# Reordering three engines' work in the MLP phase of an adaLN transformer block

## The chip, the cores and the metric

The kernel runs on one core of one Trainium2 chip. The metric is device time in microseconds (us) for one launch that computes the whole block for all 8 batches. Engines are named as in the profile: PE (TensorE), DVE (VectorE), ACT (ScalarE), POOL (GpSimd), and SP, which here only issues DMAs.

## The reference, cut to what matters

Per batch of 512 tokens and 256 features: layer norm with a modulation, causal attention, residual; then layer norm with a modulation, an MLP with 1024 hidden features whose hidden activations are cut 2 out of 4, and again a residual.

```python
h = _layernorm(x) * (1 + ca) + sa
x = x + ga * attn(h)
h = _layernorm(x) * (1 + cb) + sb          # x - mean, over sqrt(var + 1e-5)
hid = silu(h @ w_gate) * (h @ w_up)
# in every group of 4 neighbours of hid: keep the 2 of largest magnitude
# (ties to the lower position), the other two become 0
x = x + gb * (hid_sparse @ w_down)
```

Every matmul is fp32 in quality: each operand is split into a high part and a remainder (`hi`, `lo`), and three passes are summed (hi·hi, hi·lo, lo·hi).

## The kernel before, in words

The program has two phases. The attention phase takes the first 1285 us of the span and is untouched; it leaves each batch's attention output in `attn_T` in DRAM. The MLP phase takes the rest, about 320 us.

Every engine runs a hand-written list of instructions in order, and engines meet only through semaphores; so the order of the calls in each engine's `batch(b)` is the schedule.

One batch of the MLP is 8 units (`unit_no(b, c, j)`: half c is 0 or 1, j is 0 to 3; I write (c,j)). A unit is 128 hidden features by 512 tokens; the weights are laid out so that the four units of one half hold the four neighbours of each group, which makes the 2-of-4 choice elementwise between units. One unit goes through:

- PE `gate_up`: 12 matmuls into a gate bank and an up bank of PSUM (two of each, by turns). It waits until `hid` of the unit two before is done.
- ACT `silu_of`: silu of the gate bank. DVE `hidden`: times the up bank, into `hid`. ACT `magnitude`: its absolute value, into `mag`.
- After the half's last unit, DVE `rank_part` in four parts, one behind each `hidden` of the next half: part 0 is one comparison (three units wide), part 1 two comparisons (two wide and one wide), part 2 the counting of wins (four instructions), part 3 `keep`, which masks the four `hid` units in place.
- ACT `kept_his` rounds the four masked units (kept_hi), POOL `kept_lo` subtracts (the remainder kept_lo). PE `down` then multiplies each unit with the down weights, 6 matmuls.

So half 0 of batch b is ranked under the units of half 1, and half 1 of batch b under the half 0 of batch b+1. PE runs one `down` of the batch before between two `gate_up`.

The next batch is prepared meanwhile. PE `turn_attn(b+1)` transposes the attention output behind unit (0,2). DVE `residual` (L1090) adds x to it; `statistics` (L1099) computes mean and variance, and begins with a wait of its own and has another in the middle; `pick_mods` (L1108) copies that batch's two pairs of modulation values. POOL `layernorm_scale` (L955) makes the scale and the shift in four instructions on 128x4 numbers: var_eps, neg_mean, rstd (a power of -0.5, L961), shift. ACT `normalize` (L995) applies them in four instructions; PE `turn_h` transposes the result, between `down(b-1,1,1)` and `gate_up(b,1,3)`; ACT `modulate` and `h_hi`, DVE `h_lo` finish the matmul operand of batch b+1.

The output of a batch leaves through ACT `scale_y` (y_T, when all 8 `down` are summed), PE `turn_y(b-2)` behind `gate_up(b,0,0)`, DVE `final`, and a store from SP. SP's loads of x and of the attention output for batch b+1 wait until `residual(b)` has read the buffers.

Where these stood before the change: on DVE, `residual(b+1)` came behind `keep` of the batch before (the end of half 0), then `statistics`, `pick_mods`, and only then `hidden(b,1,0)`. On POOL, `layernorm_scale(b+1)` came behind all four kept_lo of half 1 of batch b-1. On ACT, `normalize(b+1)` stood between `silu_of(b,1,0)` and `magnitude(b,1,0)`. In batch 0, `residual(1)` stands behind `hidden(0,2)` already, with no ranking beside it. The last batch prepares none.

Of the kernel before, what the change touches and what calls it, by code (L numbers as in the profile page):

```python
# [32 lines left out]
GROUP = 4  # L33
# [29 lines left out]
def wait_alone(eng, semaphore, value):  # L63

    eng.wait_ge(semaphore, value)
    eng.nop(nofuse=True)
# [761 lines left out]
def mlp_phase(nc, x, attn_T, wd_in, out, mods, shared):  # L828
# [3 lines left out]
    with ExitStack() as ctx:  # L832
# [76 lines left out]
        def unit_no(b, c, j):  # L909
            return b * UNITS + c * GROUP + j  # L910
# [37 lines left out]
        @block.gpsimd  # L948
        def _(pool):
            pool.memset(minus_half[:, :], -0.5).then_inc(constants, 1)  # L950
            pool.memset(ident[:, :], 0.0).then_inc(constants, 1)
            pool.wait_ge(constants, 2)
            pool.affine_select(out=ident[:, :], in_=ident[:, :], compare_op=ALU.not_equal, fill=1.0, base=0,
                               pattern=[[-1, P]], channel_multiplier=1).then_inc(constants, 1)

            def layernorm_scale(b):
                wait_alone(pool, stats_ready, b)
                pool.tensor_scalar(var_eps[:, :], mv[:, :, 1], LN_EPS, 1.0, ALU.add, ALU.mult).then_inc(norm_steps, 1)
                pool.tensor_scalar(neg_mean[:, :], mv[:, :, 0], -1.0, 1.0, ALU.mult, ALU.mult).then_inc(norm_steps, 1)
                pool.wait_ge(norm_steps, 4 * b - 2)  # L960
                pool.tensor_tensor(rstd[:, :], var_eps[:, :], minus_half[:, :], ALU.pow).then_inc(norm_steps, 1)  # L961
                pool.wait_ge(norm_steps, 4 * b - 1)
                pool.tensor_tensor(shift[:, :], neg_mean[:, :], rstd[:, :], ALU.mult).then_inc(norm_steps, 1)

            def kept_lo(b, c):
                for j in range(GROUP):
                    pool.wait_ge(kept_hi, unit_no(b, c, j) + 1)
                    pool.tensor_tensor(kept[c][1][:, j, :], hid[c][:, j, :], kept[c][0][:, j, :].bitcast(F32),  # L968
                                       ALU.subtract).then_inc(kept_ready, 1)

            def batch(b, first=False, last=False):
                if not first:
                    kept_lo(b - 1, 1)
                if not last:
                    layernorm_scale(b + 1)
                kept_lo(b, 0)

            for n in range(2):
                pool.wait_ge(stage_hi, n + 1)
                pool.tensor_tensor(part(n, 1), stage[n], part(n, 0).bitcast(F32), ALU.subtract).then_inc(down_weights_ready, 1)  # L980
            batch(0, first=True)
            for b in range(1, B - 1):
                batch(b)
            batch(B - 1, last=True)
            kept_lo(B - 1, 1)


        @block.scalar
        def _(act):
# [25 lines left out]
            def silu_of(b, c, j):  # L1015
                act.wait_ge(unit_done, unit_no(b, c, j) + 1)
                act.activation(silu[j % 2][:, :], gate_ps[j % 2][:, :], ACT.Silu).then_inc(silu_done, 1)  # L1017

            def magnitude(b, c, j):
                act.wait_ge(hid_ready, unit_no(b, c, j) + 1)  # L1020
                act.activation(mag[c][:, j, :], hid[c][:, j, :], ACT.Abs).then_inc(mag_ready, 1)  # L1021

            def unit(b, c, j):
                silu_of(b, c, j)
                magnitude(b, c, j)
# [18 lines left out]
            def batch(b, first=False, last=False, y_after=True):  # L1044
                for j in range(GROUP):
                    unit(b, 0, j)
                    if first and j == 1:
                        weight_hi(range(2))
                if not first:
                    kept_his(b - 1, 1)  # L1050
                if first:
                    act.wait_ge(down_weights_ready, 2)
                silu_of(b, 1, 0)
                if not last:
                    normalize(b + 1)
                magnitude(b, 1, 0)
                unit(b, 1, 1)
                if first:
                    modulate(b + 1, turn_no(b + 1) - KT)
                unit(b, 1, 2)  # L1060
                if not last and not first:
                    modulate(b + 1, turn_no(b + 1) - KT)
                if not last:
                    act.wait_ge(unit_done, unit_no(b, 1, 3) + 1)
                    h_hi(b + 1)
                unit(b, 1, 3)
                if last:
                    kept_his(b, 0)
                if not first:
                    scale_y(b - 1, y_after)  # L1070
                if not last:
                    kept_his(b, 0)
# [12 lines left out]
        def _(dve):  # L1085
# [22 lines left out]
            def pick_mods(b, after=True):  # L1108
                if after:
                    dve.wait_ge(h2_full_ready, KT * (b - 1))  # L1110
                dve.tensor_copy(mod_ln[:, 0:2], mods[:, 2 * CB:2 * CB + 2, bass.ds(b, 1)].rearrange("p m o -> p (m o)"))\
                   .then_inc(mod_picked, 1)
                dve.tensor_copy(mod_ln[:, 2:4], mods[:, 2 * SB:2 * SB + 2, bass.ds(b, 1)].rearrange("p m o -> p (m o)"))\
                   .then_inc(mod_picked, 1)
# [7 lines left out]
            def hidden(b, c, j, reused=True):  # L1122

                dve.wait_ge(silu_done, unit_no(b, c, j) + 1)
                if reused:
                    dve.wait_ge(kept_ready, unit_no(b - 1, c, j) + 1)
                dve.tensor_tensor(hid[c][:, j, :], up_ps[j % 2][:, :], silu[j % 2][:, :], ALU.mult).then_inc(hid_ready, 1)  # L1127
# [45 lines left out]
            def batch(b, first=False, last=False, y=True, stores=True):  # L1173
                turn = turn_no(b)
                for j in range(GROUP):
                    hidden(b, 0, j, reused=not first)
                    if not first:
                        rank_part(b - 1, 1, j)
                    if j == 0 and y:
                        final(b - 2, turn, stores)  # L1180
                    if j == (2 if first else 3) and not last:
                        residual(b + 1, turn + (KT if y else 0))
                if not last:
                    statistics(b + 1)
                    pick_mods(b + 1, after=not first)
                for j in range(GROUP):
                    if j == GROUP - 1 and not last and not first:
                        h_lo(b + 1)
                    hidden(b, 1, j, reused=not first)
                    if j == GROUP - 2 and first:  # L1190
                        h_lo(b + 1)
                    rank_part(b, 0, j)
# [174 lines left out]
```

## Time and profile before

| | us |
|---|---|
| median of 3 runs | 1604.27 (1603.64 to 1606.87) |
| the profiled execution | 1606.52 |
| its span | 1604.7 |
| PE busy in the span | 1537.0 |
| DVE busy | 1320.3 |
| ACT busy | 1130.8 |
| POOL busy | 964.4 |
| MLP phase, from its first matmul | 1285.9 to 1604.7 |

The profile's granted TensorE clock is 0.988 over the whole span. The slices of the page are 40 us long; the MLP phase fills the last eight, where the PE row reads 89999996 in tenths. A batch of the MLP is shorter than one slice, so that nothing of its order shows there: the timeline and the chain of waits are the views for it.

### The profile page before, as it was taken

What the parts mean: (1) busy time and instruction counts of PE and PEld (TensorE: products, weight loads), DVE (VectorE), ACT (ScalarE), POOL (GpSimd) and SP (SyncE); (2) the same over time, 40 slices, a digit from 0 to 9 for tenths busy, and PEclk for the clock granted to TensorE, in tenths of its full rate; (3) what the DMA queues carried; (4) which work ended last, traced back from release to release, by engine and by line L of the source; (5) the groups of instructions that cost most, each with busy time, mean ns of one, the idle gap of its engine ahead of it and who ended that gap; (6) DMA issues with size and microseconds to landing.
All of it is one profiled execution on the core that took longest, in us unless ns stands there. A gap on an engine that the chain in (4) does not pass through costs nothing. (4 is left out here: it accounts for less than half of the span.)

```text
span 1604.7 us, 25650 instructions
## 1 busy us (share of the span) xinstructions
PE 1537.0 (96%) x8368; PEld 1336.8 (83%) x8368; DVE 1320.3 (82%) x2808; ACT 1130.8 (70%) x2515; POOL 964.4 (60%) x1220
## 2 busy tenths in 40 slices
PE   5799999999999999999999999999999789999996
PEld 5688888888888888888888888888888667777775
DVE  5788888888888888888888888888888758887876
ACT  4677787777777777877787777777777655545552
POOL 2467756775676667666766666676656624333444
PEclk9899999999999999999999999999999899999998
DMA  6454565446554655555464546555655520111100
GB/s 223 110 93 86 87 127 93 86 86 124 96 86 86 115 90 101 101 97 96 91 119 86 86 86 123 96 86 86 125 98 96 117 92 27 53 40 40 40 14 26
DMA packets 455461, 144.81 MB, mean 90 GB/s; under 512 B 435360, under 2 KB 447648, under 8 KB 455328
## 3 DMA queue, kind: packets, MB, share of 16 engines
q1 hardware_dynamic: 455328, 143.18, 46.2%
q8 instruction: 66, 1.08, 0.3%
q14 instruction: 67, 0.55, 0.1%
HBM read 25.70 MB, written 8.39 MB: 21 GB/s over the span
## 5 line engine op out<-in xcount | busy, mean ns | idle before, releaser
L382 POOL TENSOR_SCALAR probs<-probs,row_inv 128x512 f32<-128x512 f32 (+3 forms) x512 | 265.5, 539 | 408.3 <-DVE row_inv L636 390.2
L388 POOL TENSOR_TENSOR half_lo<-probs,half_hi 128x512 f16<-128x512 f32 (+3 forms) x512 | 498.6, 1005 | 17.9 <-DMA turned_lo<-half_lo 14.9
L480 ACT ACTIVATE probs<-probs,neg_max 128x512 f32<-128x512 f32 (+3 forms) x512 | 285.2, 558 | 266.3 <-DVE neg_max L631 265.9
L631 DVE CUSTOM_DVE_ANT_0 probs<-probs,key_rel 128x512 f32<-128x512 f32 (+3 forms) x512 | 268.8, 544 | 56.3 <-DVE probs L625 1.5
L625 DVE TENSOR_SCALAR probs<-ring 128x512 f32<-128x512 f32 (+1 forms) x384 | 227.5, 593 | 3.3 <-POOL half_lo L388 1.6
L448 ACT CAST half_hi<-probs 128x512 f16<-128x512 f32 (+3 forms) x512 | 208.1, 459 | 6.1 <-POOL probs L382 3.1
L454 ACT ACTIVATE pT_hi<-turned_hi 128x1664 fp32r<-128x1664 f16 x128 | 204.4, 1597 | 2.3 <-DMA turned_hi<-half_hi 2.3
L968 POOL TENSOR_TENSOR kept_lo<-hid,kept_hi 128x512 fp32r<-128x512 f32 x64 | 103.1, 1645 | 165.0 <-ACT kept_hi L1030 165.0
L612 DVE TENSOR_SCALAR pT_lo<-turned_lo 128x1664 fp32r<-128x1664 f16 x128 | 179.1, 1399 | 4.2 <-DMA turned_lo<-half_lo 4.0
L705 PE MATMUL ring<-kT_hi,qT_hi 128*128 128x512 f32 (+3 forms) x512 | 167.4, 327 | 14.0 <-DVE kT_lo L598 13.8
L774 PE MATMUL ring<-pT_lo,v_hi 128*128 128x512 f32 (+3 forms) x512 | 166.7, 326 | 0.0
L774 PE MATMUL ring<-pT_hi,v_lo 128*128 128x512 f32 (+3 forms) x512 | 166.1, 324 | 0.0
L705 PE MATMUL ring<-kT_lo,qT_hi 128*128 128x512 f32 (+3 forms) x512 | 165.9, 324 | 0.0
L705 PE MATMUL ring<-kT_hi,qT_lo 128*128 128x512 f32 (+3 forms) x512 | 165.5, 323 | 0.0
L774 PE MATMUL ring<-pT_hi,v_hi 128*128 128x512 f32 (+3 forms) x512 | 162.5, 317 | 1.3 <-ACT pT_hi L454 1.3
L705 PE MATMUL ring<-wv_gate_up_hi,hT_lo 128*128 128x256 f32 x512 | 144.9, 283 | 0.0
L705 PE MATMUL ring<-wv_gate_up_lo,hT_hi 128*128 128x256 f32 x512 | 144.8, 283 | 0.0
L705 PE MATMUL ring<-wv_gate_up_hi,hT_hi 128*128 128x256 f32 x512 | 144.3, 282 | 0.0
L598 DVE TENSOR_TENSOR kT_lo<-ring,kT_hi 128x512 fp32r<-128x512 f32 x128 | 88.5, 692 | 43.6 <-ACT kT_hi L431 43.6
L705 PEld LDWEIGHTS ring<-kT_hi,qT_hi 128*128 128x128 f32 x512 | 97.6, 191 | 30.4 <-DVE kT_lo L598 19.8
L598 DVE TENSOR_TENSOR zT_lo<-ring,zT_hi 128x512 fp32r<-128x512 f32 x128 | 88.6, 692 | 38.9 <-ACT zT_hi L431 38.9
L705 PE MATMUL ring<-hT_hi,wq_hi 128*128 128x512 f32 x256 | 108.6, 424 | 6.9 <-DVE wv_gate_up_lo L535 6.7
(174 smaller groups left out, 4083.1 us busy)
## 6 DMA issues: line engine op xcount, KB each, us to landing
xin<-x SPq DMA_DIRECT2D x9, 512.0 KB, 4.8
out<-y_out SPq DMA_DIRECT2D x8, 512.0 KB, 2.9
attn_T<-out_T SPq DMA_DIRECT2D x7, 512.0 KB, 4.0
x<-x SPq DMA_DIRECT2D x7, 512.0 KB, 4.1
attn_in<-attn_T SPq DMA_DIRECT2D x7, 512.0 KB, 5.0
turned_hi<-half_hi SPq DMA_TRANSPOSE x128, 4.0
turned_lo<-half_lo SPq DMA_TRANSPOSE x128, 4.3
stage_pT<-wqT SPq DMA_DIRECT2D x2, 512.0 KB, 4.8
```

The costliest lines, as they stand in the source:

```text
L382: pool.tensor_scalar(blk, blk, row_inv[:, n:n + 1], PROB_SCALE, ALU.mult, ALU.mult).then_inc(probs_ready, 1)
L388: pool.tensor_tensor(half[1][:, cols], probs[:, AREA[i]:AREA[i] + WIDTH[i]], half[0][:, cols], ALU.subtract).then_inc(half_lo_ready, 1)
L448: act.copy(half[0][:, HALF_AT[i]:HALF_AT[i] + WIDTH[i]], probs[:, AREA[i]:AREA[i] + WIDTH[i]]).then_inc(half_hi_ready, 1)
L454: act.activation(pT[0][:, :, :], turned[0][:, :, :], ACT.Copy, scale=1.0 / PROB_SCALE).then_inc(pT_hi_ready, 1)
L480: act.activation(blk, blk, ACT.Exp, bias=neg_max[:, i:i + 1], scale=-1.0, accum_out=row_sum[:, n:n + 1]).then_inc(exp_done, 1)
L598: dve.tensor_tensor(parts[1], ring_as(use, parts[1]), parts[0].bitcast(F32), ALU.subtract).then_inc(ring_freed, 1)
L612: dve.tensor_scalar(pT[1][:, :, :], turned[1][:, :, :], 1.0 / PROB_SCALE, None, ALU.mult).then_inc(pT_lo_ready, 1)
L625: dve.tensor_scalar(probs[:, start:end], ring[USE[use] % RING][:, 0:end - start], limit, -limit, ALU.min, ALU.max).then_inc(ring_freed, 1)
L631: dve.tensor_tensor_reduce(blk, blk, key_rel[:, S - WIDTH[i]:S], -SLOPE[h], 3e38, ALU.add, ALU.min, neg_max[:, i:i + 1]).then_inc(max_read ...
L705: mm = pe.matmul(out, l, r, start=(n == 0), stop=(n == len(terms) - 1))
L774: mm = pe.matmul(bank[:, j * P:S].rearrange("p (a n) -> p a n", n=P), l, r, start=(j == 0 and n == 0), stop=(j == TT - 1 and n == 2))
L968: pool.tensor_tensor(kept[c][1][:, j, :], hid[c][:, j, :], kept[c][0][:, j, :].bitcast(F32), ALU.subtract).then_inc(kept_ready, 1)
```

## The change

On DVE, `pick_mods(b+1)` moves behind `hidden(b,0,1)`, `residual(b+1)` behind `hidden(b,0,2)` and the counting, ahead of `hidden(b,0,3)`; `statistics(b+1)` moves behind `hidden(b,0,3)`, ahead of `keep`. More exactly, residual at j == 2 is issued behind rank part 2, and statistics at j == 3 ahead of rank part 3. Batch 0 keeps its statistics where they were.

On POOL, `layernorm_scale(b+1)` moves from behind four kept_lo to between the second and the third. On ACT, the magnitude of unit (1,0) and the silu of unit (1,1) come ahead of `normalize(b+1)`; the magnitude of (1,1) comes behind it. PE's and SP's lists are unchanged, and so is every instruction and every semaphore count.

```diff
-            def kept_lo(b, c):
-                for j in range(GROUP):
+            def kept_lo(b, c, units=range(GROUP)):
+                for j in units:
...
             def batch(b, first=False, last=False):          # POOL
                 if not first:
-                    kept_lo(b - 1, 1)
+                    kept_lo(b - 1, 1, range(2))
                 if not last:
                     layernorm_scale(b + 1)
+                if not first:
+                    kept_lo(b - 1, 1, range(2, GROUP))
                 kept_lo(b, 0)
...
-                silu_of(b, 1, 0)                            # ACT
+                unit(b, 1, 0)
+                silu_of(b, 1, 1)
                 if not last:
                     normalize(b + 1)
-                magnitude(b, 1, 0)
-                unit(b, 1, 1)
+                magnitude(b, 1, 1)
                 if first:
                     modulate(b + 1, turn_no(b + 1) - KT)
                 unit(b, 1, 2)
...
                 for j in range(GROUP):                      # DVE
                     hidden(b, 0, j, reused=not first)
+                    if j == 1 and not last:
+                        pick_mods(b + 1, after=not first)
+                    if j == 3 and not first and not last:
+                        statistics(b + 1)
                     if not first:
                         rank_part(b - 1, 1, j)
                     if j == 0 and y:
                         final(b - 2, turn, stores)
-                    if j == (2 if first else 3) and not last:
+                    if j == 2 and not last:
                         residual(b + 1, turn + (KT if y else 0))
-                if not last:
+                if first:
                     statistics(b + 1)
-                    pick_mods(b + 1, after=not first)
```

## Rows read from the trace of the kernel before

**Rows 1.** Stages: window, length, busy us by engine, granted clock, DMA share, GB/s.
```profile
1470.60:1508.32 37.72, 36.26 (x169) 29.23 (x169) 29.86 (x46) 19.37 (x36) 15.59 (x13) 1.00 0.12 42
1546.03:1573.30 27.27, 27.27 (x121) 22.56 (x121) 23.09 (x27) 11.60 (x21) 13.30 (x8) 1.00 0.06 20
```

**Rows 2.** Timeline of PE: start, duration, instruction, idle before and its releaser.
```profile
1458.98 1.07 PE L1233 MATMUL turn_ps<-ident,xin 128*128 128x128 f32 x8 [0.63 <-ACT xin L999]
1460.61 0.50 PE L1246 MATMUL gate_ps<-hT_hi,wv_gate_up_hi 128*128 128x512 f32 x1 [0.57 <-DVE hid L1127]
```

**Rows 3.** Chain of waits, batches 4 and 5: start, us on the chain, what.
```profile
1456.76 2.08 ACT xin L999 x4
...
1468.12 1.28 ACT y_T L1041 x2
...
1469.53 1.06 PE turn_ps L1216 x8
```

**Rows 4.** Timeline of DVE, batch 4 and the first hid of batch 5.
```profile
1443.63 0.68 DVE L1145 TENSOR_TENSOR wins<-wins,beats 128x1024 bf16<-128x1024 bf16 x1
1445.34 0.69 DVE L1127 TENSOR_TENSOR hid<-up_ps,silu 128x512 f32<-128x512 f32 x1 [1.03 <-ACT silu L1017]
1445.95 3.59 DVE L1151 SCALAR_TENSOR_TENSOR hid<-wins,hid 128x512 f32<-128x512 bf16 x4
1449.46 1.28 DVE L1096 TENSOR_TENSOR x<-turn_ps,x 128x512 f32<-128x512 f32 x2
1450.84 1.40 DVE L1102 BATCH_NORM_STATS2 bn<-x 128x6 f32<-128x256 f32 x4
...
1452.65 0.59 DVE L1111 COPY mod_ln<-mods 128x2 f32<-128x2 f32 x1
...
1453.22 0.68 DVE L1127 TENSOR_TENSOR hid<-up_ps,silu 128x512 f32<-128x512 f32 x1
1453.82 1.74 DVE L1134 TENSOR_TENSOR beats<-mag 128x1536 bf16<-128x1536 f32 x1
...
1471.98 0.69 DVE L1127 TENSOR_TENSOR hid<-up_ps,silu 128x512 f32<-128x512 f32 x1 [2.24 <-ACT silu L1017]
```

**Rows 5.** Timeline of ACT: the silu of unit (1,0), batch 4.
```profile
1450.10 0.59 ACT L1017 ACTIVATE silu<-gate_ps 128x512 f32<-128x512 f32 x1
```

**Rows 6.** Timeline of POOL, batch 4: first, second and fourth kept_lo, rstd.
```profile
1447.37 1.63 POOL L968 TENSOR_TENSOR kept_lo<-hid,kept_hi 128x512 fp32r<-128x512 f32 x1 [8.56 <-ACT kept_hi L1030]
1448.95 1.75 POOL L968 TENSOR_TENSOR kept_lo<-hid,kept_hi 128x512 fp32r<-128x512 f32 x1
1451.90 1.30 POOL L968 TENSOR_TENSOR kept_lo<-hid,kept_hi 128x512 fp32r<-128x512 f32 x1
...
1453.84 2.60 POOL L961 TENSOR_TENSOR rstd<-var_eps,minus_half 128x4 f32<-128x4 f32 x1
```

**Rows 7.** Timeline of batch 0, POOL: rstd and shift.
```profile
1303.48 1.03 POOL L961 TENSOR_TENSOR rstd<-var_eps,minus_half 128x4 f32<-128x4 f32 x1
1304.59 0.86 POOL L963 TENSOR_TENSOR shift<-neg_mean,rstd 128x4 f32<-128x4 f32 x1
```

**Rows 8.** Timeline of batch 0, DVE: mod_ln copies to the first comparison.
```profile
1302.65 0.14 DVE L1111 COPY mod_ln<-mods 128x2 f32<-128x2 f32 x1
...
1303.03 0.69 DVE L1127 TENSOR_TENSOR hid<-up_ps,silu 128x512 f32<-128x512 f32 x1
1303.64 1.75 DVE L1134 TENSOR_TENSOR beats<-mag 128x1536 bf16<-128x1536 f32 x1
```

**Rows 9.** Timeline of ACT, batch 0: silu (1,0) and modulate.
```profile
1302.40 0.60 ACT L1017 ACTIVATE silu<-gate_ps 128x512 f32<-128x512 f32 x1 [0.79 <-PE up_ps L1246]
...
1309.86 1.43 ACT L1007 ACTIVATE h_full<-turn_ps,mod_ln 128x512 f32<-128x512 f32 x2
```

**Rows 10.** Chain of waits: the first turn of y (batch 2).
```profile
1356.39 1.06 PE turn_ps L1216 x8
```

**Rows 11.** Timeline of DVE, batch 1: hid (0,3).
```profile
1332.22 0.69 DVE L1127 TENSOR_TENSOR hid<-up_ps,silu 128x512 f32<-128x512 f32 x1 [0.60 <-ACT silu L1017]
```

## The prediction

> **What bounds the kernel now.** I read the stages first, then PE's timeline, then the chain of waits, then DVE, POOL and ACT beside each other. Only the MLP phase is touched, some 320 us of the span. There a batch takes 37.72 us, of which PE is busy 36.26, and the clock is at its full level (granted 1.00) [rows 1]. Durations of neighbouring matmuls overlap, so I count work by pace: in the last batch, where nothing stops PE, 121 matmuls take 27.27 us, 0.227 us each (a record or so may be missing or over) [rows 1]. A batch has 144 such matmuls (96 gate and up, 48 down), 32.65 us, and three turns of eight short ones at about 0.87, 2.6 us: 35.25 us. So PE loses about 2.5 us per batch, and that is all this change can win: over six batches (1 to 6) 15 us, with batch 0 a little more.
>
> Where are the 2.5? PE waits 0.63 us for `normalize` ahead of the turn of h, and 0.57 more for hid of unit (1,1) behind it [rows 2]; the turn of y waits for y_T; the rest is what two restarts cost. The chain behind them goes back over `normalize` (1456.76) to shift, rstd and the end of the four kept_lo [rows 3, 6], and these hang on `keep` [rows 4]. hid (1,1) is late only because its silu stands behind `normalize` on ACT.
>
> **A frame for the sum.** T is the start of a turn of y, K the start of `keep` in that batch. For batch 5, T = 1469.53 [rows 3]; one batch of 37.73 before, T = 1431.80. There K = T + 14.15, silu (1,0) starts at K + 4.15 [rows 5], rstd at K + 7.89 [rows 6], `normalize` at K + 10.81 = T + 24.96, the turn of h at T + 27.18, gate (1,3) at T + 28.81 [rows 2 to 4].
>
> **DVE.** The counting ends at T + 12.43 (1443.63 plus 0.60, as starts overlap by 0.08), then DVE idles 1.03 us for the silu of (0,3) [rows 4]. In this gap go `pick_mods` and `residual`. pick_mods costs 0.38 from first copy to next hid when POOL is quiet [rows 8] and 0.57 when not [rows 4]; its new place is behind the kept_lo of half 0, so 0.38. residual costs 1.28 less 0.08. The front of the batch comes 0.45 sooner against T, because y_T is then no longer late (below): hid (0,0) at T + 2.0 in place of 2.45 [rows 4]. So hid (0,3) comes at 12.43 - 0.45 + 0.38 + 1.20 = T + 13.56, the time its silu allows anyway (T + 13.54). statistics adds 1.81 us (1450.84 to 1452.65) and hid 0.61: the new K is T + 15.98, 1.83 later than now.
>
> PE does not feel that: hid (1,0) now follows silu (1,0) directly and ends at K + 4.77 + 0.68 = T + 21.43, before T + 22.10 (now 1453.22 + 0.68) [rows 4]. Half 1's kept values come 1.8 us later; the first `down` that wants them starts near T + 20.9, when kept_lo 0, begun at K + 1.42, is done (K + 3.05). SP's loads leave some 5 us sooner, with nobody behind them but a store whose buffer is wanted a batch later: nothing.
>
> **POOL.** The first kept_lo starts at K + 1.42 and the second ends at K + 4.75 [rows 6]. Scale starts there, not behind all four: 2.5 us less. The same three steps as now put rstd's start at K + 5.38 (0.64 behind the end of the last kept_lo, 1453.20, to 1453.84 [rows 6]; 0.63 by the unrounded ends). The first comparison follows hid (1,0) at K + 4.77 + 0.60 = K + 5.37. Here is the point of the whole forecast. When rstd starts 0.02 us behind the comparison it takes 2.60 us, ending 0.88 after the comparison; when it starts 0.16 ahead it takes 1.03 [rows 4, 6 to 8]. POOL's four-number instruction waits until DVE's comparison of two SBUF operands ends. The new distance (0.01 behind) is nearly the present one (0.02), so I take "comparison first": it ends at K + 7.11 and rstd at K + 7.99. Then a second wait arises that is not there now: hid (1,1) no longer waits for silu, so the two-wide comparison starts at K + 7.63 and takes two of its three units, 1.21. shift, issued at K + 8.07, waits for it, as in batch 0, where shift took 0.86 and ended 0.06 after the comparison [rows 7, 8]. It ends at K + 8.90, and `normalize` starts at K + 8.95 (now K + 10.81). Against T that is 24.93: the later K gives nearly all of POOL's 1.9 us back.
>
> The Trainium skill (SBUF — State Buffer, "Who interferes with whom") says the shared port pair goes to whoever starts first and for the whole instruction. The trace agrees with the waiting of rstd and shift, but not with the rest: in batch 0 the comparison started 0.16 us into rstd and still took 1.75, like 1.74 in batch 4 [rows 4, 7, 8]. By the page's rule rstd would hold the two-wide comparison back from K + 7.63 to K + 7.99, shift and `normalize` would be 0.36 later.
>
> **ACT and PE behind it.** `normalize` takes 2.08, the turn of h starts 0.14 after its end (K + 11.17 = T + 27.15, as now), but gate (1,3) needs no wait: hid (1,1) is long done, and its silu came before `normalize`. It starts 1.07 later at K + 12.24 = T + 28.22, 0.59 sooner than now. From there 36 matmuls, 8.16 us, to the next turn of y: K + 20.40. Is y_T in time? From the end of `normalize` (K + 11.03): mag, silu, hid (1,2), mag at 0.53 to 0.75 each bring modulate to K + 13.33 and K + 14.8; h_hi waits for gate (1,3) and runs K + 15.2 to 16.3, h_lo to 17.1, hid (1,3) to 17.7, mag 18.4, y_T 18.5 to 19.8, plus 0.14. Yes, with 0.5 to spare, so the wait and its restart are gone. The remaining two kept_lo run from K + 9 to K + 12.1, before hid (1,2) (K + 12.07, wanting the third only) and the `down` of PE. kept_his for half 0 then end at K + 21.9, silu and hid (0,0) follow at K + 22.4 = T' + 2.0, which closes the frame. New period 15.98 + 20.40 = 36.38 us against 37.73: **1.35 us per batch**, for batches 2 to 6, 6.75 us.
>
> Batch 1 has no turn of y early on and less room for residual: hid (0,3) waits for its silu 0.60 only [rows 11] and comes about 1.0 late (0.38 + 1.20 - 0.60, hid at 1333.2), K = 1335.6, next T = 1356.0 against 1356.39 [rows 10]: 0.4 us. In batch 0, silu (1,1) ahead of `normalize` cannot come before PE has done 12 more matmuls (1302.40 + 2.72 [rows 9]), so `normalize` starts at 1305.7, 0.2 late; the turn of h ends 3.29 later, and modulate starts at 1308.96 in place of 1309.86 [rows 9]: 0.9 us for batch 1's operand, for which PE waits. The last batch and the tail change nothing.
>
> Sum: 6.75 + 0.4 + 0.9 = 8.0 us. The profiled execution is 1606.5, so such a one would be 1598.5 (span 1596.7); the median lies 2.25 below the profiled one, so **1596.3 us**.
>
> **The rivals.**
> 1. *rstd wins the port* (begins 0.1 us or more before the comparison's start, or the tie falls its way). rstd ends at K + 6.4, shift waits only for the first comparison and `normalize` starts at K + 7.20. The turn of h no longer waits: PE's work alone, 35.3 us, is the period. 2.4 us for five batches, 2.1 for batch 1, 0.9: gain 15 us, 1589 us. For it: a tie within 0.01 us. Against: the tie is nearer to the losing row (0.02 behind) than to the winning one (0.16 ahead).
> 2. *rstd holds back the comparison*, the page's rule as a mechanism here: 0.36 us in six batches, 2.2 us less: gain 5.8, 1598.5 us. Against: the 1.75 of batch 0.
> 3. *K slips further*: residual or statistics are dearer in their new place, or the counting ends later. The gain is used up once K stands 1.35 us later than computed (T + 17.3). A copy at 0.57 and a residual at 1.38 (to the next start in rows 4) give 0.37 of it, a gain of 6; all of it, near 1604.
> 4. *Slower: DVE does not let POOL in*. Today nothing follows the comparison for 4.3 us, as DVE waits for the silu of (1,1); now hid and two more comparisons follow at once. If rstd has to wait for all of them (end K + 9.53), `normalize` starts at K + 10.74, against T 1.8 later than now; the period is 38.17, 0.44 longer; batch 1 loses 1.4, batch 0 keeps 0.9: 2.7 us slower, 1607 us. It decides from `normalize` at K + 10.3 on. For it: such a sequence is new. Against: kept_lo and keep do alternate (the first kept_lo gets in behind the third keep, which the fourth keep shows by ending only at 1449.54) [rows 4, 6]. A wait for half of that gives no change.
>
> **How the numbers follow.** Forecast 0.46; rival 1 0.20; rival 2 0.10; rival 3 0.12; rival 4 and its half 0.12. A measurement of this kernel can tell about 0.2% (3.2 us) from no change. Faster by more than that: forecast, rivals 1 and 2, and a small part of rival 3, 0.78. Within it: 0.15. Slower by more: only rival 4 with something over its 2.7 us, 0.07. The range reaches from rival 1 to where rival 3 has taken two thirds of the gain: 1588.5 to 1602.5. The forecast's own range is 1594 to 1599.
>
> **What would show it.** K at T + 16 with hid (0,3) hardly waiting; rstd near 2.6 us and shift near 0.8 in batches 1 to 6 (rival 1: rstd 1.0); the order kept_lo, kept_lo, rstd, shift, kept_lo, kept_lo on POOL; `normalize` at K + 9; PE's wait behind the turn of h gone, its wait ahead of it grown to about 1 us (rival 1: gone too); turns of y 36.4 us apart (rival 1: 35.3; rival 4: 38.2). I am wrong if the period does not fall, or if PE waits at `gate_up(b,1,2)` for hid (1,0).

## The result, and the profile after

| | before | after |
|---|---|---|
| median of 4 runs each, us | 1604.53 (1603.64 to 1606.87) | 1593.64 (1592.01 to 1596.08) |
| ratio | | 0.9933, 95% interval 0.9919 to 0.9948 |
| profiled execution / span, us | 1606.52 / 1604.7 | 1596.08 / 1594.2 |
| steady turns of y apart, us | 37.72 | 35.55 |

The change makes the kernel 10.9 us (0.7%) faster. Forecast were 1596.3 and 8.0 us. The direction, the place and the bound were right; the way there was not quite the forecast one. In the experiments, three executions in a slow state (5300.5, 1902.3 and 1627.4 us) are left out of all medians and ratios.

First the stages. Below, before and after stand for the two kernels. This is a steady batch of after, as in [rows 1]: length, busy us of PE, PEld, DVE, ACT, POOL, granted clock, DMA share, GB/s.

```profile
1464.86:1500.39 35.53, 35.52 (x170) 29.44 (x169) 28.70 (x46) 19.74 (x36) 16.05 (x13) 1.00 0.13 45
```

PE was busy 36.26 of 37.72 us; now it is busy 35.52 of 35.53. The forecast's count of PE's work, 35.25 us, is nearly reached: PE is the bound. PE's waits from 1290 to 1540 in after (engine, line, whom it waited for, us in total, times, longest):

```profile
PE turn_ps L1238 <- ACT xin L1001: 2.7, 2, 2.1
PE gate_ps L1251 <- DVE hT_lo L1121: 1.5, 1, 1.5
PE gate_ps L1251 <- DVE hid L1129: 1.4, 2, 0.8
```

The two waits of [rows 2] came in every batch. Both are gone from batch 2 on, and so is the one for y_T. Left ahead of the turn of h are batch 0 (2.1 us in one piece, which was not there before) and 0.64 us in batch 1. The other two lines are waits in batch 1 that before has as well (hT_lo there 2.19 us).

Now the steady batch on DVE in after (the lines that answer to [rows 4]: start, duration, instruction, idle before and its releaser). The turn of y starts at T = 1429.16 in PE's timeline, keep at K = 1445.05.

```profile
1436.22 0.15 DVE L1113 COPY mod_ln<-mods 128x2 f32<-128x2 f32 x1
...
1442.65 0.69 DVE L1129 TENSOR_TENSOR hid<-up_ps,silu 128x512 f32<-128x512 f32 x1
1443.26 1.39 DVE L1104 BATCH_NORM_STATS2 bn<-x 128x6 f32<-128x256 f32 x4
...
1445.05 2.47 DVE L1153 SCALAR_TENSOR_TENSOR hid<-wins,hid 128x512 f32<-128x512 bf16 x4
1448.77 0.69 DVE L1129 TENSOR_TENSOR hid<-up_ps,silu 128x512 f32<-128x512 f32 x1 [1.25 <-POOL kept_lo L968]
1449.38 2.15 DVE L1136 TENSOR_TENSOR beats<-mag 128x1536 bf16<-128x1536 f32 x1
1451.46 0.68 DVE L1129 TENSOR_TENSOR hid<-up_ps,silu 128x512 f32<-128x512 f32 x1
1452.06 1.81 DVE L1136 TENSOR_TENSOR beats<-mag 128x1024 bf16<-128x1024 f32 x2
```

The four keep run through in 2.47 us; before they took 3.59, as kept_lo got in between. hid (1,0), at 1448.77, then waits only for the first kept_lo. And POOL in the same batch, as in [rows 6]:

```profile
1446.45 3.47 POOL L968 TENSOR_TENSOR kept_lo<-hid,kept_hi 128x512 fp32r<-128x512 f32 x2 [10.79 <-ACT kept_hi L1032]
1450.00 1.58 POOL L958 TENSOR_SCALAR var_eps<-mv 128x4 f32<-128x4 f32 x1
1451.67 0.20 POOL L959 TENSOR_SCALAR neg_mean<-mv 128x4 f32<-128x4 f32 x1
1451.95 1.02 POOL L961 TENSOR_TENSOR rstd<-var_eps,minus_half 128x4 f32<-128x4 f32 x1
1453.05 0.28 POOL L963 TENSOR_TENSOR shift<-neg_mean,rstd 128x4 f32<-128x4 f32 x1
```

The wait for the comparison, which rstd had before (2.60), now falls on var_eps: 1.58 in place of 0.20. rstd stands 0.11 us ahead of the next comparison and takes 1.02. `normalize` follows on ACT at K + 8.31, in the chain before at K + 10.81 [rows 3]:

```profile
1453.36 2.08 ACT L1001 ACTIVATE xin<-x,shift,rstd 128x256 f32<-128x256 f32 x4 [2.58 <-POOL shift L963]
```

Batch 0 went the other way than [rows 7]: there rstd was 1.03 and PE did not wait for `normalize`.

```profile
1304.68 2.56 POOL L961 TENSOR_TENSOR rstd<-var_eps,minus_half 128x4 f32<-128x4 f32 x1
1307.31 1.22 POOL L963 TENSOR_TENSOR shift<-neg_mean,rstd 128x4 f32<-128x4 f32 x1
```

```profile
1310.78 1.94 PE L1238 MATMUL turn_ps<-ident,xin 128*128 128x128 f32 x8 [2.08 <-ACT xin L1001]
```

That line, from PE's timeline, shows a second price: the turn took 1.94 in place of 1.07 us. From 1310.78 to 1312.72 the granted clock is 0.50: after its idle 2.08 us PE ran at the lower of its two levels (1.2 in place of 2.4 GHz). The matmuls behind the turn stay at 0.43 us apart in place of 0.23 until 1314.16.

Where the 11.55 us of the MLP phase (318.8 to 307.3 us, by PE's first matmul at 1285.9 and 1286.9) are:

| stretch | before | after | saved |
|---|---|---|---|
| first matmul to the first turn of y [rows 10] | 70.5 | 71.1 | -0.6 |
| five steady batches | 188.6 | 177.8 | 10.8 |
| last turn of y in the steady part to the end | 59.7 | 58.5 | 1.3 |

The attention phase came out 1.05 us longer in that execution. Its code is the same in every kernel here, and over all their traces the first matmul of the MLP comes anywhere from 1281.8 to 1286.9, so that 1.05 is scatter.

### The profile page after: what moved, and what is told of

The parts are those of the page before. It is cut to its first block and busy times, and to the rows that moved or that the text cites. A ratio compares the mean times of both kernels' runs of the same rounds, so it can differ in the third digit from the quotient of the medians.

```text
span 1594.2 us, 25650 instructions
## 1 busy us (share of the span) xinstructions
PE 1533.7 (96%) x8368; PEld 1338.9 (84%) x8368; DVE 1314.4 (82%) x2808; ACT 1133.3 (71%) x2515; POOL 970.7 (61%) x1220
## 5 line engine op out<-in xcount | busy, mean ns | idle before, releaser
L968 POOL TENSOR_TENSOR kept_lo<-hid,kept_hi 128x512 fp32r<-128x512 f32 x64 | 106.8, 1696 | 149.9 <-ACT kept_hi L1032 149.9
```

## The experiments

Each was timed against runs of the kernel before on the same chip; "turns" is the steady distance of the turns of y in its trace.

| kernel | ratio to before (95%) | median, us | turns, us |
|---|---|---|---|
| before | 1 | 1604.5 | 37.72 |
| ACT's edit alone | 0.9953 (0.9934 to 0.9972) | 1596.3 | 36.84 |
| DVE's edit alone | 1.0110 (1.0090 to 1.0129) | 1622.3 | 39.6 to 40.5 |
| POOL's edit alone | 0.9982 (0.9969 to 0.9995) | 1601.2 | 37.26 |
| ACT's and POOL's | 0.9962 (0.9947 to 0.9976) | 1597.9 | 37.00 |
| DVE's and ACT's | 1.0133 (1.0117 to 1.0150) | 1627.0 | 41.00 |
| DVE's and POOL's | 0.9992 (0.9982 to 1.0001) | 1603.9 | 37.15 |
| all three (after) | 0.9933 (0.9919 to 0.9948) | 1593.6 | 35.55 |
| after, again | 0.9928 (0.9913 to 0.9943) | 1592.6 | 35.56 |

So the three edits do not add up: DVE's alone or with ACT's is the worst thing to do, and on top of the other two it is worth 1.45 us per batch.

### ACT's edit alone

```diff
-                silu_of(b, 1, 0)
+                unit(b, 1, 0)
+                silu_of(b, 1, 1)
                 if not last:
                     normalize(b + 1)
-                magnitude(b, 1, 0)
-                unit(b, 1, 1)
+                magnitude(b, 1, 1)
```

> Only ACT's edit (magnitude (1,0) and silu (1,1) ahead of normalize), DVE and POOL as before. Theory 'serial chain' (the change wins because hid (1,1) no longer waits behind normalize, and because normalize itself comes earlier): here only the first half is there. rstd still loses to the three-wide comparison and shift now waits for the two-wide one, so normalize comes about 0.6 us later than before, but gate (1,3) needs no hid: turns of y about 37.0 us apart (before 37.73), 0.7 us per batch, in all 4 to 5 us faster than before. Rival 'only normalize counts' (the turn of h bounds the batch, hid (1,1) is hidden anyway): 0 to 4 us slower than before.

Turns 36.84 (expected 37.0). 7.9 us faster by the medians, more than the 4 to 5 expected; by the traces five steady batches give 4.4 of it, the stretch up to the first turn of y 2.3 (68.2 in place of 70.5) and the tail 1.2, by which two traces of one kernel can differ as well (the last experiment). The mechanism in the steady batch came as written; POOL's timeline in this kernel:

```profile
1484.81 2.59 POOL L961 TENSOR_TENSOR rstd<-var_eps,minus_half 128x4 f32<-128x4 f32 x1
1487.48 0.83 POOL L963 TENSOR_TENSOR shift<-neg_mean,rstd 128x4 f32<-128x4 f32 x1
```

shift waits for the two-wide comparison (0.83 in place of 0.20), PE's wait ahead of the turn of h grows from 0.65 to 1.27 us, and the one behind it and that for y_T vanish. "Only normalize counts" has fallen: normalize came later and the kernel is faster.

### DVE's edit alone

```diff
+                    if j == 1 and not last:
+                        pick_mods(b + 1, after=not first)
+                    if j == 3 and not first and not last:
+                        statistics(b + 1)
...
-                    if j == (2 if first else 3) and not last:
+                    if j == 2 and not last:
                         residual(b + 1, turn + (KT if y else 0))
-                if not last:
+                if first:
                     statistics(b + 1)
-                    pick_mods(b + 1, after=not first)
```

> Only DVE's edit. keep starts 1.6 to 1.8 us later, and the scale still stands behind all four kept_lo. Theory 'serial chain': scale, normalize, hid (1,1) and gate (1,3) all move later with keep, turns of y about 39 us apart, 8 to 11 us slower than before. Rival 'DVE's move is what wins' (statistics out of the way of hid (1,0), nothing lost on POOL): 3 to 10 us faster.

18 us slower, in the expected direction and nearly twice its size. The four kept_lo ahead of scale take 7.50 us here (5.84 before), as they contend with the comparison that now comes earlier, and the first stretch, up to the first turn of y, takes 75.1 us (70.5 before). There is a second price that neither the forecast nor the expectation counted. PE's idle time ahead of the turn of h is 2.56 to 3.17 us in this kernel, and in four of the six batches some 2.5 to 3.5 us at a granted clock of 0.50 to 0.54 follow, for example:

```profile
1507.49:1510.88 3.39, 3.39 (x9) 2.60 (x9) 3.39 (x5) 2.17 (x4) 0.00 (x0) 0.54 0.00 0
```

A batch without such a stretch is 39.6 us long, one with it 40.1 to 40.5. So the range of the turns in the table is the clock's, and it is a part of the missing size.

### POOL's edit alone

```diff
                 if not first:
-                    kept_lo(b - 1, 1)
+                    kept_lo(b - 1, 1, range(2))
                 if not last:
                     layernorm_scale(b + 1)
+                if not first:
+                    kept_lo(b - 1, 1, range(2, GROUP))
```

> Only POOL's edit. The statistics are ready about 6.8 us behind keep's start K, two kept_lo are done at K + 4.75, so scale starts at K + 6.9, a little before hid (1,0): rstd is issued at K + 7.4, ahead of the comparison at K + 7.9, and takes 1.0 us in place of 2.6, shift waits for the comparison, normalize starts at K + 9.7 in place of K + 10.8. Theory 'serial chain': 1.1 us per batch, turns of y 36.6 apart, 6 to 7 us faster than before. Rival 'POOL's move pays only with DVE's' (statistics come too late for it): within 1 us of before.

Turns 37.26, half a microsecond per batch and 3 us in all, where 6 to 7 were expected. I had put rstd 0.5 us ahead of the comparison. It came 0.08 behind, and lost:

```profile
1523.96 2.55 POOL L961 TENSOR_TENSOR rstd<-var_eps,minus_half 128x4 f32<-128x4 f32 x1
```

```profile
1523.17 0.13 DVE L1113 COPY mod_ln<-mods 128x2 f32<-128x2 f32 x1
...
1523.28 0.68 DVE L1129 TENSOR_TENSOR hid<-up_ps,silu 128x512 f32<-128x512 f32 x1
1523.88 1.75 DVE L1136 TENSOR_TENSOR beats<-mag 128x1536 bf16<-128x1536 f32 x1
```

With no kept_lo beside them the copies are short, hid comes sooner, and scale, released by the statistics as hid is about to start, does not get ahead. "POOL's move pays only with DVE's" is nearer to the truth: its scale now waits 2.2 us for the statistics.

### ACT's and POOL's edits, without DVE's

Against after:

```diff
-                    if j == 1 and not last:
-                        pick_mods(b + 1, after=not first)
-                    if j == 3 and not first and not last:
-                        statistics(b + 1)
...
-                    if j == 2 and not last:
+                    if j == (2 if first else 3) and not last:
                         residual(b + 1, turn + (KT if y else 0))
-                if first:
+                if not last:
                     statistics(b + 1)
+                    pick_mods(b + 1, after=not first)
```

> ACT's and POOL's edits, DVE as before. Theory 'serial chain': normalize at K + 9.7 with K early, hid (1,1) long done, PE does not stall at the turn of h: turns of y 35.3 to 35.6 us apart, as after; and batch 0 keeps its copies between statistics and hid, so that rstd wins the port there: 2 us less in batch 0 than after. 11 to 15 us faster than before, that is equal to after or up to 3 us faster than after. Rival 'all three parts are needed': 3 to 8 us slower than after.

Turns 37.00, slower than ACT's edit alone (36.84), 4 us slower than after. "All three parts are needed" holds. POOL here:

```profile
1487.21 1.43 POOL L963 TENSOR_TENSOR shift<-neg_mean,rstd 128x4 f32<-128x4 f32 x1
```

shift was issued 0.43 us into the two-wide comparison, just as in ACT's edit alone, but was let in only after the one-wide comparison behind it as well (1.43 in place of 0.83). So POOL does not get its turn at every change of instruction on DVE. This is a small piece of the rival that the prediction called "DVE does not let POOL in". The gain of 11 to 15 us that the serial chain promised did not come: rstd lost to the comparison in every steady batch, 0.08 us behind it, as in POOL's edit alone.

### DVE's and ACT's edits, without POOL's

```diff
-                    kept_lo(b - 1, 1, range(2))
+                    kept_lo(b - 1, 1)
                 if not last:
                     layernorm_scale(b + 1)
-                if not first:
-                    kept_lo(b - 1, 1, range(2, GROUP))
```

> The changed kernel without POOL's edit: scale again behind all four kept_lo. Theory 'POOL's edit is what pays for the later keep': as in DVE's edit alone the four kept_lo end 8.9 us or more behind K and normalize starts at K + 10.9 to K + 12, but hid (1,1) is not behind it; turns of y 38.2 to 39.3 us apart, 3 to 8 us slower than before (1607 to 1612). Rival 'ACT's edit carries the gain, whatever POOL does' (it gave 7.4 us alone): 3 to 8 us faster than before.

22.6 us slower than before, far beyond the 3 to 8 expected. The four kept_lo take 8.49 us, among three comparisons, and PE waits for `normalize` in every batch:

```profile
1475.10 1.06 PE L1236 MATMUL turn_ps<-ident,xin 128*128 128x128 f32 x8 [3.86 <-ACT xin L999]
```

The theory is right, the size wrong, and the kept_lo are not what was missed: they end at K + 9.9 and `normalize` starts at K + 12.2, the far end of what was expected. Missed was the clock. Behind each of these waits PE runs for 3.4 us or more at the lower level:

```profile
1476.26:1479.64 3.38, 3.38 (x9) 2.64 (x8) 2.91 (x5) 1.97 (x3) 0.00 (x0) 0.50 0.00 0
```

Eight matmuls take 0.43 us each there in place of 0.23, 1.6 us per batch. With the wait that makes the period: 35.55 + 3.86 + 1.6 = 41.0. Some 10 of the 22.6 us are thus the clock, not the schedule itself.

### DVE's and POOL's edits, without ACT's

```diff
-                unit(b, 1, 0)
-                silu_of(b, 1, 1)
+                silu_of(b, 1, 0)
                 if not last:
                     normalize(b + 1)
-                magnitude(b, 1, 1)
+                magnitude(b, 1, 0)
+                unit(b, 1, 1)
```

> The changed kernel without ACT's edit. Theory: normalize at about K + 8.3 as after, but gate (1,3) waits for hid (1,1), whose silu stands behind normalize, 3.85 us behind normalize's start (as before): turns of y near 36.1 us apart, 3 to 4 us slower than after (about 1597). Rival 'hid (1,1) is hidden once normalize is early': same as after.

Turns 37.15 (36.1 expected), 10 us slower than after: in the times nothing of the gain is left, in the steady batch 0.56 us. PE's timeline shows the restored waits, one for hid (1,1) behind the turn of h, one for y_T:

```profile
1496.51 0.50 PE L1251 MATMUL gate_ps<-hT_hi,wv_gate_up_hi 128*128 128x512 f32 x1 [0.57 <-DVE hid L1129]
1505.41 1.06 PE L1221 MATMUL turn_ps<-ident,y_T 128*128 128x128 f32 x8 [0.28 <-ACT y_T L1043]
```

From the turn of h (1494.87) to the turn of y are 10.54 us, in after 9.10 (1455.59 to 1464.69). I had counted 0.55 of these 1.44 us, the wait for hid, but not the later y_T and the restarts.

### Batch 0's copies back in their old place

```diff
-                    if j == 1 and not last:
-                        pick_mods(b + 1, after=not first)
+                    if j == 1 and not last and not first:
+                        pick_mods(b + 1)
...
                 if first:
                     statistics(b + 1)
+                    pick_mods(b + 1, after=False)
```

> The changed kernel, but in batch 0 the modulation copies stand between statistics and hid (1,0) again, as before. Theory 'batch 0 loses a port race': without the copies rstd is issued 0.08 us behind the three-wide comparison and takes 2.56, then shift waits for the two-wide one; with them rstd is ahead (1.03), and batch 0's turn of h comes 1.5 to 2.5 us sooner: 1 to 2 us faster than after (1592). Rival 'PE's wait in batch 0 comes from ACT's new order' (silu (1,1) ahead of normalize): no difference from after.

1591.8 us, ratio 0.9920 (0.9909 to 0.9932). In the times alone that isn't clear of after, as the intervals overlap; the trace settles that the copies are the cause. From the first matmul to the first turn of y it takes 67.4 us, 3.7 less than after. rstd is ahead of the comparison again, shift as in [rows 7], and the turn of h is without a wait and at full pace (POOL, then PE):

```profile
1303.60 1.03 POOL L961 TENSOR_TENSOR rstd<-var_eps,minus_half 128x4 f32<-128x4 f32 x1
1304.70 0.86 POOL L963 TENSOR_TENSOR shift<-neg_mean,rstd 128x4 f32<-128x4 f32 x1
```

```profile
1307.89 1.06 PE L1239 MATMUL turn_ps<-ident,xin 128*128 128x128 f32 x8
```

ACT's new order is in this kernel too, so the rival (ACT's order makes the wait) has fallen.

How the copies do it can be read from DVE in this kernel and in the second trace of after (the last experiment), whose batch 0 lies within 0.02 us of it. First with the copies, then without:

```profile
1302.48 0.38 DVE L1107 BATCH_NORM_AGGREGATE mv<-bn 128x2 f32<-128x6 f32 x4
1303.76 1.75 DVE L1136 TENSOR_TENSOR beats<-mag 128x1536 bf16<-128x1536 f32 x1
```

```profile
1302.46 0.63 DVE L1107 BATCH_NORM_AGGREGATE mv<-bn 128x2 f32<-128x6 f32 x4
1303.74 1.75 DVE L1136 TENSOR_TENSOR beats<-mag 128x1536 bf16<-128x1536 f32 x1
```

The comparison does not move, for hid (1,0) waits for its silu either way. The end of the statistics moves: with hid, which has to wait, right behind it, the aggregation ends 0.23 us later than with a copy behind it. It releases var_eps, which starts at 1303.26 in place of 1303.03, and rstd falls from 0.16 ahead of the comparison to 0.08 behind. All eight traces without the copies in this place have 0.62 or 0.63 there, all six with them 0.38; and where hid stands behind but need not wait (the steady batches of the experiment after next) it is 0.38 too. Why the aggregation ends later is not shown.

### The first kept_lo a little later

```diff
                 for j in units:
+                    if c == 1 and j == 0 and b < LAST:
+                        wait_alone(pool, kept_hi, unit_no(b, c, j) + 1)
                     pool.wait_ge(kept_hi, unit_no(b, c, j) + 1)
```

> The changed kernel, with one empty POOL instruction ahead of the first kept_lo of half 1 in batches 0 to 6, so that it comes some 0.03 to 0.1 us later (K + 1.42 or more, where it stood before, in place of K + 1.40). Theory 'a race of 20 ns at the port': kept_lo gets in ahead of the fourth keep again, the four keep take 3.59 in place of 2.47, hid (1,0) comes at K + 4.8 in place of K + 3.7, rstd loses to the comparison as was forecast: turns of y about 36.4 apart, 4 to 5 us slower than after (about 1598). Rival 'keep runs through for another reason' (ACT idle before it, order of DVE's list): keep 2.47, turns 35.5 to 35.6 apart, same as after.

The first kept_lo came at K + 1.46 and keep still took 2.47. Turns 35.56, time 1595.4 (0.9944, interval 0.9932 to 0.9957), not clear of after. My theory of a 20 ns race has fallen.

### Statistics ahead of hid (0,3)

```diff
                 for j in range(GROUP):
+                    if j == 3 and not first and not last:
+                        statistics(b + 1)
                     hidden(b, 0, j, reused=not first)
-                    if j == 3 and not first and not last:
-                        statistics(b + 1)
```

> The changed kernel with statistics(b+1) one place earlier on DVE, ahead of hid (0,3), so that keep follows hid directly and ACT's magnitude (0,3) ends just before the first kept_hi, both as before the change. Theory 'how keep is entered decides whether kept_lo gets in ahead of the fourth keep': keep takes 3.59 us again, hid (1,0) comes at K + 4.8, rstd meets the comparison as in the forecast (2.6 us, shift waits too), turns of y 36.0 to 36.4 us apart, 2 to 4 us slower than after. Rival 'the late place of keep in the batch alone lets it run through': keep 2.47, turns 35.5 apart, same as after.

keep follows hid directly, the first kept_lo comes at K + 1.42 exactly as before the change, and keep takes 2.49. Turns 35.48, 1595.3 us (0.9937, interval 0.9922 to 0.9951), no different from after. The theory has fallen as well.

### ACT's magnitude (0,3) late

```diff
+                    if j == 3 and not first and not last:
+                        silu_of(b, 0, 3)
+                        act.wait_ge(stats_ready, b + 1)
+                        magnitude(b, 0, 3)
+                    else:
-                    unit(b, 0, j)
+                        unit(b, 0, j)
```

> The changed kernel, but ACT's magnitude (0,3) waits for the statistics, so that it ends at about K + 0.68 and the first kept_hi follows it, as before the change; DVE's list is that of the changed kernel. If ACT's side decides the order at the port: first kept_lo at K + 1.42, keep 3.59, turns of y 36 or more apart, 2 to 4 us slower than after. If DVE's side decides (what stands ahead of keep): keep 2.47, turns 35.5, same as after.

keep 2.47, turns 35.57, 1593.7 us: ACT's side does not decide. In the nine traces with DVE's edit in which a kept_lo is waiting (all but the next experiment's), keep of half 1 takes 2.46 to 2.49 in the steady batches, in the four without it 3.58 or 3.59. Some part of DVE's list is the cause.

The traces narrow it further. The last batch prepares no batch, so neither residual nor statistics stand ahead of its keep. In after:

```profile
1548.99 3.59 DVE L1153 SCALAR_TENSOR_TENSOR hid<-wins,hid 128x512 f32<-128x512 bf16 x4
1550.41 7.36 POOL L968 TENSOR_TENSOR kept_lo<-hid,kept_hi 128x512 fp32r<-128x512 f32 x4 [8.12 <-ACT kept_hi L1032]
```

keep follows hid (0,3) directly, hid (1,0) waits behind it, the first kept_lo is issued at K + 1.42: all as in the kernel with statistics ahead of hid (0,3), where keep took 2.49. Here it takes 3.59. So neither what stands directly ahead of keep nor what waits behind it decides. What is left is residual or statistics a few instructions ahead; which of the two, and why, stays open.

### Scale ahead of all kept_lo

On top of the kernel with batch 0's copies restored:

```diff
-                if not first:
-                    kept_lo(b - 1, 1, range(2))
                 if not last:
                     layernorm_scale(b + 1)
                 if not first:
-                    kept_lo(b - 1, 1, range(2, GROUP))
+                    kept_lo(b - 1, 1)
```

> The previous variant with batch 0's copies restored, and scale ahead of all four kept_lo of half 1 on POOL. Theory 'PE is the bound now': normalize comes 0.5 us or more sooner (K + 7.7, now behind silu (1,1)), and the turns of y stay 35.5 to 35.8 us apart; only batch 1, where PE still waited 0.64 us for normalize, gains: within 1 us of that variant, 1591 to 1592.5. Rival 'normalize still bounds the batch': 0.3 us or more per batch less, 1590 or below. Against both: hid (1,0) waits for the first kept_lo, which comes at K + 5.8 in place of K + 3.7; if PE waits for it, 1593 to 1596.

1588.4 us, ratio 0.9897 (0.9879 to 0.9915): the best version, 17 us faster than the runs of before beside it and 4.2 us faster than after, which ran beside it too (0.9928, interval 0.9913 to 0.9943; the two intervals just touch). That is below the 1591 to 1592.5 expected; by the time alone it would be the rival's. Its steady batch:

```profile
1457.03:1492.41 35.38, 35.38 (x169) 29.51 (x168) 30.22 (x46) 19.61 (x36) 16.57 (x13) 1.00 0.13 45
```

PE is busy all of it. normalize comes at K + 6.12 in place of K + 8.31, 2.2 us sooner, and the batch gives only 0.18 us for it: in after the turn of h started 0.41 us behind the matmul ahead of it, here 0.23. But for that the steady part was PE-bound already, as the theory has it. The rest of its gain is in batches 0 and 1 (no wait for normalize in either), and most of that is the restored copies: the stretch up to the first turn of y is 67.0 us here, 67.4 with the copies alone and 71.1 in after. By the traces scale's new place is worth 0.4 us there and 0.9 in five steady batches.

### The changed kernel again

No edit.

> The changed kernel once more. Theory 'the last batch and tail differ by where the clock dips fall, not by the change': its steady turns are again 35.55 us apart, while from the last turn of y of the steady part to the end it may take 58.2 or, with a second dip as in the trace of before, 59.5 us. Rival: 58.2 as in the first trace, always. Time within 1.5 us of 1593.6, and 1 to 2 us above the variant that restores the copies of batch 0.

Steady turns 35.56, batch 0 as in the first trace (wait 2.08, rstd 2.55). From the last steady turn of y to the end it took 59.7 us, not 58.5. In this trace PE waited 2.11 us for the last kept_lo and went on at 0.43 us per matmul instead of 0.23:

```profile
1580.54 0.65 PE L1263 MATMUL down_ps<-kept_hi,wd_hi 128*128 128x512 f32 x1 [2.11 <-POOL kept_lo L968]
1580.98 0.63 PE L1263 MATMUL down_ps<-kept_lo,wd_hi 128*128 128x512 f32 x1
1581.41 0.63 PE L1263 MATMUL down_ps<-kept_hi,wd_lo 128*128 128x512 f32 x1
```

So did the trace of before (2.10, then 0.63 us matmuls). In the first trace of after that wait was 0.94 and no slow stretch followed. The 1.3 us in the last row of my table are thus mostly the chance of one execution, not the change.

## Why the prediction was right, and where not

**PE's losses as the ceiling: right.** 35.25 us of work and 37.72 of period put the ceiling near 2.4 us per batch. It got 2.17. (The work is 35.37 us by the kernel with scale ahead of all kept_lo, where PE never waits.)

**DVE's costs: right.** K came at T + 15.89 (15.98 forecast), with hid (0,0) at T + 1.96 (2.0) and hid (0,3) at T + 13.49 (13.56), where its silu lets it. The copies cost 0.14 instead of 0.38, which that wait swallows; the 0.38 read from [rows 8] was mostly hid waiting for its silu (1302.40 plus 0.60 [rows 9]). Nobody waited for the later keep.

**ACT's part: right.** The wait behind the turn of h and the one for y_T are gone; without ACT's edit they are back, and with them 1.6 us per batch.

**What failed: the order at the port.** Two steps of POOL's part assumed that the present order would repeat. The first is that the second kept_lo ends at K + 4.75 and hid (1,0) starts at K + 4.77, which rests on kept_lo getting in ahead of the fourth keep. keep ran through, and hid (1,0) came at K + 3.72, 1.05 us sooner, bounded by the first kept_lo. The second follows from it: rstd meets the three-wide comparison, 0.01 us behind its start. The comparison had started at K + 4.33, and it was var_eps that waited for it, until K + 6.53. One wait for one comparison was paid as foreseen, but by the first of the four instructions; after it rstd was ahead of the next comparison and shift nearly free. `normalize` came at K + 8.31 (8.95 forecast) and against T 0.73 us sooner than forecast (T + 24.20 for 24.93). That is most of the difference between the forecast 1.35 and the measured 2.17 per batch: PE arrived at the turn of h at nearly the same time as its operand. The period of rival 1 (35.3) came, by another road than rival 1's.

**Rival 1, rstd wins in every batch:** right on the period and on rstd (1.02), wrong on why. **Rival 2** (rstd holds the comparison back, the Trainium skill's rule of SBUF — State Buffer, "Who interferes with whom", for the whole instruction): in after rstd starts at 1451.95, the comparison at 1452.06, and the two comparisons take 1.81, just as undisturbed (1.82 before). The trace again disagrees with that half of the rule. The other half, full blocking, it bears out: var_eps 1.58, issued 0.62 into the comparison and done 0.05 after its end. **Rival 3** (K slips): it did not. (Its place in the range was off: two thirds of the gain gone is 1601.6, not 1602.5.) **Rival 4** (DVE does not let POOL in): not in after; a small form of it is in the kernel with ACT's and POOL's edits.

**Batches 0 and 1: wrong sign.** Forecast was 1.3 us won, measured 0.6 lost. I had moved the copies out from between the statistics and hid (1,0) and valued only ACT's order; what the copies' place does to the port was put at nothing. Without them the aggregation ended 0.23 us later, so var_eps came later against an unmoved comparison, and rstd fell from 0.16 ahead to 0.08 behind. Here the double wait that I had forecast for the steady batches happened (rstd 2.56, shift 1.22), and the clock dip came on top. Restoring the copies took it away.

The parts then sum to 8.0 forecast against -0.6 + 10.8 + 1.3 = 11.5 in one pair of traces, 10.9 in the medians. Two misses of opposite sign, and the tail, stand behind a forecast that is 2.7 us off. That it came so near is in part luck: the measured time lies just outside the forecast's own range (1594 to 1599), and the kernel without the loss in batch 0 took 1591.8, nearer to rival 1 (1589).

## What to carry to other kernels

Where two engines contend for one port, read the distance in time between their instructions, and do not trust that an order repeats when anything ahead of it is moved: recompute the whole neighbourhood, or treat each meeting as two cases. Moves on different engines are one edit if one delays what the other brings forward; DVE's later keep cost 18 us until POOL's scale was taken out from behind kept_lo. A wait of PE can cost twice, once as idle time and once as slow matmuls behind it, so look at the granted clock behind every longer wait. Look at the first batch apart: it has other neighbours, and there the same edit lost.

## What the runs showed of the hardware that I had not expected

- A 128x4 tensor_scalar on POOL (var_eps) waits for DVE's comparison as well as the tensor_tensor ones do: 1.58 us in place of 0.20.
- rstd's start against the comparison's start decided wherever the two met: 0.16 and 0.11 us ahead it takes 1.02 to 1.03, 0.02 to 0.08 behind it takes 2.54 to 2.60.
- A waiting POOL instruction is let in at the next change of DVE instruction in some kernels and passed over in others, steadily in each: shift, issued 0.43 us into the same comparison, took 0.83 in one kernel and 1.43 in another; kept_lo, issued at K + 1.42, got in ahead of the fourth keep before the change, and in after in the last batch, but not in the steady batches with statistics moved ahead of hid. What decides is open.
- A group of four small DVE instructions (the aggregation, 128x2 from 128x6) ended 0.23 to 0.25 us later, and released POOL that much later, when the instruction behind it had to wait than when a copy stood there.
- PE's waits cost a second time in part of the cases: after 2.08 us idle the turn of h in batch 0 took 1.94 in place of 1.07 us; after 2.56 us a slow stretch followed in two batches of DVE's edit alone and not in two others; after 3.86 us one of 3.4 us at a granted clock of 0.50 or little more followed in each batch of DVE's and ACT's edits.
